# GpSimd makes the scan inputs of two states in sixteen, and the state ring has five buffers instead of six

### What is the reference?

```python
def step(h, inp):
    d_t, B_t, C_t, x_t = inp
    dA = jnp.exp(d_t[..., None] * A)
    h = h * dA + d_t[..., None] * B_t[:, None, :] * x_t[..., None]
    y_t = jnp.sum(h * C_t[:, None, :], axis=-1)
    return (h, y_t)
...
delta = jax.nn.softplus(jnp.einsum('blr,dr->bld', dt_lo, dt_proj_w) + dt_proj_b)
y = y + x * D
y = y * silu(z)
out = jnp.einsum('bld,ed->ble', y, out_proj_w)
```

### What does the change do?

GpSimd makes the inputs of states 4 and 8 of each chunk, one block of 128x512 at a time, in its own order between its products with C, from delta times x and a row of B that a DMA has spread over the partitions. VectorE and TensorE leave out their parts for these two states, B is stored beside C in device memory, and the ring of states has five buffers.

```diff
-    HR, HCR = 6, 4
+    HR, HCR = 5, 4
...
+        ball = pool.sb("B_on_all", [P, BLK])
+        other_inp = pool.sb("state_input_by_pool", [P, C, BLK])
...
+        POOL_STATES = (4, 8)
+        POOL_INPUTS = {n * C - 10: (n, 0) for n in POOL_STATES}
+        POOL_INPUTS.update({n * C - 7: (n, 1) for n in POOL_STATES})
+        POOL_INPUTS.update({n * C - 5: (n, 2) for n in POOL_STATES})
+        POOL_INPUTS.update({n * C - 3: (n, 3) for n in POOL_STATES})
+        B_LEAD = 4
+
+        def pool_steps(step):
+
+            return step // S * len(POOL_STATES) + sum(n < step % S for n in POOL_STATES)
+
+        def dve_steps(step):
+            return step - pool_steps(step)
...
-                        sp.dma_start(c_rows[ch * S:ch * S + S, :], raw_bc[S:2 * S, ch % 2, :]).then_inc(s_cr, 16)
+                        sp.dma_start(bc_rows[ch * 2 * S:(ch + 1) * 2 * S, :], raw_bc[:, ch % 2, :]).then_inc(s_cr, 16)
...
+                    if n + B_LEAD in POOL_STATES:
+                        if pool_steps(step + B_LEAD):
+                            sp.wait_ge(s_di, pool_steps(step + B_LEAD) * C)
+                        at += B_LEAD
+                        sp.dma_start(ball[:, :], bc_rows[at:at + 1, :].broadcast_to([P, BLK])).then_inc(s_Bs, 16)
...
+                    if j in POOL_INPUTS:
+                        n, c = POOL_INPUTS[j]
+                        if c == 0:
+                            pl.wait_ge(s_Bs, (pool_steps(ch * S + n) + 1) * 16)
+                            pl.wait_ge(s_dx, 2 * ch + 2)
+                        pl.tensor_tensor(other_inp[:, c, :], dx[:, ch % 2, c, :], ball[:, :], ALU.mult).then_inc(s_di, 1)
                     pl.wait_ge(s_h, g + 1)
...
-                        if j % C == C - 1 and j < U - 1 and step + 2 < CHS * S:
+                        if j % C == C - 1 and j < U - 1 and step + 2 < CHS * S and (step + 2) % S not in POOL_STATES:
                             b_on_all(step + 2)
...
-                    if c == 0:
-                        dve.wait_ge(s_db, step + 1)
+                    if step % S in POOL_STATES:
+                        dve.wait_ge(s_di, pool_steps(step) * C + c + 1)
+                    elif c == 0:
+                        dve.wait_ge(s_db, dve_steps(step) + 1)
...
+                    fresh = other_inp[:, c, :] if step % S in POOL_STATES else inp[:, step % 2, c, :]
+                    dve.tensor_tensor_scan(h[:, g % HR, :], decay_bank(g)[:, :], fresh, first,
...
-                    if j % C == 2 and j < U - 2:
+                    if j % C == 2 and j < U - 2 and j // C + 1 not in POOL_STATES:
                         state_inputs(g // C + 1)
```

More of the change, by code:

```diff
@@ L61, in clear_sems @@
     def clear_sems(self):
+        if not self.sems:
+            return
         self.nc.gpsimd.sem_clear(range(self.sems[0].num, self.sems[-1].num + 1))
@@ L2089, in mamba @@
         CB = 3
-        c_rows = nc.dram_tensor("mamba_C_rows", (CHS * S, BLK), F32).ap()
+        bc_rows = nc.dram_tensor("mamba_BC_rows", (CHS * 2 * S, BLK), F32).ap()
         call = pool.sb("C_on_all", [P, CB, BLK])
+        ball = pool.sb("B_on_all", [P, BLK])
+        other_inp = pool.sb("state_input_by_pool", [P, C, BLK])
         last = pool.sb("last_state", [P, C, S])
@@ L2121, in mamba @@
         s_Cs = [pool.sem(f"C_{i}_on_all") for i in range(CB)]
-        s_cr = pool.sem("C_rows_stored")
+        s_cr = pool.sem("BC_rows_stored")
+        s_Bs, s_di = pool.sem("B_in_sbuf"), pool.sem("input_by_pool")
         s_db, s_dA, s_h = pool.sem("input_ready"), pool.sem("decay_ready"), pool.sem("state_ready")
@@ L2196, in _ @@
                         sp.wait_ge(s_hc, (step - CB + 1) * C)
+                    at = ch * 2 * S + n
                     sp.dma_start(call[:, step % CB, :],
-                                 c_rows[step:step + 1, :].broadcast_to([P, BLK])).then_inc(s_Cs[step % CB], 16)
+                                 bc_rows[at + S:at + S + 1, :].broadcast_to([P, BLK])).then_inc(s_Cs[step % CB], 16)
+                    if n + B_LEAD in POOL_STATES:
[3 more added lines that the diff above has]
+                        sp.dma_start(ball[:, :], bc_rows[at:at + 1, :].broadcast_to([P, BLK])).then_inc(s_Bs, 16)
             @block.gpsimd
@@ L2301, in b_on_all @@
                     if step:
-                        pe.wait_ge(s_db, step)
+                        pe.wait_ge(s_db, dve_steps(step))
                     pe.matmul(bankBC[:, :], pick[:, n:n + 1].broadcast_to([6 * S, P]), bc3[:, ch % 2, :], start=True, stop=True).then_inc(s_B, 1)
@@ L2475, in take_dt @@
                     if k >= 2:
-                        act.wait_ge(s_db, (k - 1) * S)
+                        act.wait_ge(s_db, dve_steps((k - 1) * S))
                     act.copy(dtl[0:DTR, :], bank[2 * S:ROWS, :]).then_inc(s_dl, 1)
@@ L2497, in take_abs @@
                     if k >= 2 and c == 0:
-                        act.wait_ge(s_db, (k - 1) * S)
+                        act.wait_ge(s_db, dve_steps((k - 1) * S))
+                        act.wait_ge(s_di, pool_steps((k - 1) * S) * C)
                     act.activation(e[:, c, :], bank[:, :], ACT.Abs).then_inc(s_ab, 1)
@@ L2689, in state_inputs @@
                     ch = step // S
-                    dve.wait_ge(s_B, step + 1)
+                    dve.wait_ge(s_B, dve_steps(step) + 1)
                     if step % S == 0:
@@ L2707, in scan @@
                     first = last[:, c, j // C:j // C + 1] if ch % NCH else 0.0
-                    dve.tensor_tensor_scan(h[:, g % HR, :], decay_bank(g)[:, :], inp[:, step % 2, c, :], first,
+                    fresh = other_inp[:, c, :] if step % S in POOL_STATES else inp[:, step % 2, c, :]
+                    dve.tensor_tensor_scan(h[:, g % HR, :], decay_bank(g)[:, :], fresh, first,
                                            ALU.mult, ALU.add).then_inc(s_h, 1)
```

### What did one profiled run look like?

The page is one execution under the profiler, slowest core; times in us unless marked ns, Lnnn a source line. Parts: engine busy times, 40 slices in busy tenths (PEclk is TensorE's granted clock), DMA queues, the critical chain, the costliest instruction groups (busy, mean ns, idle before and its releaser), DMA issues. The chain is left out here.

```text
span 2370.3 us, 35560 instructions
## 1 busy us (share of the span) xinstructions
PE 2153.3 (91%) x11892; PEld 1645.8 (69%) x11892; DVE 1725.2 (73%) x3386; ACT 1124.5 (47%) x2208; POOL 1167.4 (49%) x1035
## 2 busy tenths in 40 slices
PE   7999879999999999999979999899797989968898
PEld 5787768888888888888867778678332434323687
DVE  6454367777776767677766553677999999999776
ACT  5333255555555555555534332331565555644431
POOL 2222265666565656566522222252178787867342
PEclk9999989999999999999989999999799999899999
DMA  3000110000000000000020000100110111110101
GB/s 112 1 1 1 35 30 1 4 12 4 8 4 13 10 2 1 1 1 1 2 76 1 1 1 1 31 25 1 49 36 32 36 37 36 32 36 27 36 21 36
DMA packets 35512, 46.94 MB, mean 20 GB/s; under 512 B 6833, under 2 KB 24497, under 8 KB 35330
## 3 DMA queue, kind: packets, MB, share of 16 engines
q1 hardware_dynamic: 35330, 44.65, 6.1%
HBM read 42.41 MB, written 2.23 MB: 19 GB/s over the span
## 5 line engine op out<-in xcount | busy, mean ns | idle before, releaser
L2246 POOL TENSOR_TENSOR mamba_state_times_C<-mamba_state,mamba_C_on_all 128x512 f32<-128x512 f32 x256 | 342.3, 1359 | 129.3 <-DVE mamba_state L2708 91.4
L1650 POOL TENSOR_SCALAR attn_prob<-attn_prob,attn_inv_row_sum,attn_step_gate 128x256 f32<-128x256 f32 (+7 forms) x256 | 211.7, 828 | 253.4 <-DVE attn_inv_row_sum L1974 251.1
L103 POOL TENSOR_TENSOR gffn_hiddenT_lo<-gffn_gate_up,gffn_hiddenT_hi 128x512 fp32r<-128x512 f32 x88 | 114.5, 1301 | 395.1 <-ACT gffn_hiddenT_hi L858 394.6
L1878 ACT CAST attn_probT_hi<-banks 128x512 fp32r<-128x512 f32 (+3 forms) x384 | 172.4, 484 | 236.4 <-PE banks L1767 236.4
L2318 PE MATMUL banks<-mamba_state_times_C,all_ident 128*128 128x512 f32 x512 | 267.5, 638 | 10.8 <-POOL mamba_state_times_C L2246 9.8
L2542 ACT ACTIVATE banks<-mamba_delta,mamba_A 128x512 f32<-128x512 f32 x244 | 168.0, 690 | 175.9 <-DVE mamba_state L2708 175.3
L103 DVE TENSOR_TENSOR attn_probT_lo<-banks,attn_probT_hi 128x512 fp32r<-128x512 f32 (+3 forms) x384 | 200.2, 549 | 58.7 <-ACT attn_probT_hi L1878 57.0
L1967 DVE TENSOR_REDUCE attn_row_max<-banks 128x1 f32<-128x256 f32 (+7 forms) x256 | 192.3, 751 | 66.1 <-PE banks L1758 65.7
L1870 ACT ACTIVATE attn_prob<-banks,attn_minus_max 128x256 f32<-128x256 f32 (+7 forms) x256 | 192.5, 752 | 38.9 <-DVE attn_minus_max L1969 38.6
L2318 PEld LDWEIGHTS banks<-mamba_state_times_C,all_ident 128*128 128x128 f32 x512 | 98.1, 200 | 146.4 <-issue 88.3
L107 PE MATMUL banks<-attn_probT_hi,attn_v_hi 128*128 128x256 f32 (+1 forms) x640 | 184.6, 288 | 15.5 <-DVE attn_probT_lo L103 15.5
(11 more groups left out here) (412 smaller groups left out, 6481.0 us busy)
## 6 DMA issues: line engine op xcount, KB each, us to landing
mamba_C_on_all<-mamba_C_rows SPq DMA_DIRECT2D x64, 256.0 KB, 3.2
rffn_w<-in_f_w SPq DMA_DIRECT2D x16, 256.0 KB, 2.8
gffn_raw_w<-in_f_gate_proj_w SPq DMA_DIRECT2D x2, 1408.0 KB, 6.7
gffn_raw_w<-in_f_up_proj_w SPq DMA_DIRECT2D x2, 1408.0 KB, 9.7
gffn_raw_w<-in_f_down_proj_w SPq DMA_DIRECT2D x2, 1408.0 KB, 7.1
all_x<-in_x SPq DMA_DIRECT2D x4, 512.0 KB, 11.2
attn_wq<-in_at_wq SPq DMA_DIRECT2D x4, 512.0 KB, 3.8
attn_wo<-in_at_wo SPq DMA_DIRECT2D x4, 512.0 KB, 3.9
```

The costliest lines, as they stand in the source:

```text
L103: return eng.tensor_tensor(lo, value, hi.bitcast(F32), ALU.subtract)
L1650: pl.tensor_scalar(pr, pr, rden[:, n:n + 1], step_gate[:, b, i, h:h + 1], ALU.mult, ALU.mult).then_inc(s_sp, 1)
L1878: act.copy(pT.hi[:, lo:lo + width, i % TB * P:(i % TB + 1) * P], turn[part % 2][:, 0:width * P].rearrange("p (j q) -> p j q", j=width)).th ...
L2246: pl.tensor_tensor(hc[:, g % HCR, :], h[:, g % HR, :], call[:, g // C % CB, :], ALU.mult).then_inc(s_hc, 1)
```

### How long did it take before?

| what | value |
|---|---|
| time, median of three | 2377.51 us |
| profiled execution: time, span | 2372.04 us, 2370.3 us |
| scan stage, from the first scan to the last product with C | about 1705 to 2187 us of the span |
| busy from 1705 to 2190 us (485 us): TensorE | 423.82 us |
| VectorE | 473.18 us |
| ScalarE | 270.72 us |
| GpSimd | 363.26 us |
| granted TensorE clock in its four parts | 0.93, 0.97, 0.93, 0.93 |

### What was predicted before the run?

The prediction took VectorE to set the scan stage's pace: 4 x 2.26 + 1 x 2.26 + 3 x 0.75 = 13.6 us saved, less about 2 us for small waits, gave 11.5 us and 2366 us, range 2358 to 2375.

### What happened to the run time?

About level: a run takes 0.25% less time than it did.

The changed kernel takes 2369.80 us, the median of 20 runs, against 2375.28 us for 20 runs of the kernel before on the same chips: a ratio of 0.9975, with a 95% interval of 0.9965 to 0.9985. That is 5.5 us less, and by the interval between 3.6 and 8.3 us (2375.28 x 0.0015 and x 0.0035).

What follows compares the result with a forecast made beforehand.

Steps and rivals of the forecast that it cites:

- What bounds the stage: Scan stage: VectorE sets the pace; ScalarE's decays are its largest waits, 8.6 us in all; GpSimd has slack on average.
- state 4 counted in full: First moved state in each of four chunks: the whole input saved each time, 4 x 2.26 us.
- State 8: Second moved state: 2.26 us saved in one chunk, a third (0.75 us) in each of three preparing another, with slow scans.
- 2.8 us: At a moved state: GpSimd needs about 12.7 us, VectorE's eight scans about 9.9 us, so GpSimd falls some 2.8 us behind.
- 2 us of small waits: Scan stage: about 2 us taken off the saving for waits on the fifth buffer and on decays.
- The way to a slower kernel: GpSimd becomes the pacer around both states, its added 40.5 us all on the path: about 2400 us; slower 0.08.

### Why the direction was right and half of the gain was missing

The kernel became 5.5 us faster (0.9975, interval 0.9965 to 0.9985), where 11.5 us and 2366 us were forecast, and 2369.80 us were measured.

**What bounds the stage.** I took VectorE for the engine that sets the pace. On average it is, but not at state 4. From the input of step 3 to that of step 5, TensorE had no idle time in the first three chunks, neither before (first four lines) nor after (last four), and only in the fourth, which prepares no other, was it busy for 10.00 of 13.79 us and 8.20 of 11.60 us:

```profile
core 0: us, PE busy (x) PEld busy (x) DVE busy (x) ACT busy (x) POOL busy (x), PEclk, DMA share, GB/s
1722.36:1738.33 15.97, 15.97 (x39) 7.02 (x38) 13.62 (x11) 9.91 (x27) 12.18 (x11) 1.00 0.17 50
1847.67:1861.81 14.14, 14.14 (x35) 6.26 (x34) 13.97 (x11) 7.62 (x12) 10.33 (x10) 1.00 0.16 54
1969.32:1983.94 14.62, 14.62 (x36) 6.45 (x35) 13.53 (x12) 8.48 (x21) 10.82 (x10) 1.00 0.17 55
2094.08:2107.87 13.79, 10.00 (x22) 3.12 (x20) 13.79 (x12) 5.54 (x8) 10.81 (x10) 1.00 0.16 52
...
1730.29:1744.67 14.38, 14.38 (x35) 6.36 (x34) 11.33 (x10) 10.08 (x27) 14.35 (x13) 1.00 0.19 62
1853.45:1867.49 14.04, 14.04 (x34) 6.17 (x33) 11.82 (x11) 7.63 (x12) 14.01 (x13) 1.00 0.19 65
1974.96:1989.42 14.46, 14.46 (x35) 6.35 (x34) 11.34 (x10) 8.49 (x21) 14.43 (x13) 1.00 0.22 62
2097.03:2108.63 11.60, 8.20 (x17) 2.21 (x15) 11.60 (x11) 5.55 (x8) 11.60 (x10) 1.00 0.17 57
```

In the fourth chunk the stretch with state 4 shrank by 2.19 us, nearly the 2.26 us of one input. In the first three VectorE was busy for 11.3 to 11.8 us of 14.0 to 14.5 us after the change and waited for the rest. GpSimd had next to no idle time there either, but none in the fourth chunk, where the gain came. A full TensorE does not hold VectorE by itself (from step 7 to step 9 of the second chunk it was busy for 14.86 of 14.86 us before, and VectorE did not wait); it does where a decay stands on ScalarE behind the copy of what TensorE has yet to finish.

**The step that failed: state 4 counted in full.** The sum had 4 x 2.26 us for it. The four stretches shrank by 1.59, 0.10, 0.16 and 2.19 us, 4.0 us in sum. In the three preparing chunks VectorE came to scan 18 early and waited 2.45, 2.21 and 2.44 us for its decay (0.98, 0.17 and 0.41 us before), which stands on ScalarE behind the copy of a convolution that TensorE had not finished; in the second chunk ScalarE's wait for it was 2.47 us. I had looked for ScalarE's lumps of work at the second state and not at the first, and had not weighed TensorE's load at either. When only state 4 was moved, ScalarE took that convolution two scans later and TensorE made the next one two scans later, the waits over 2 us went, and the stretch gave 6.7 us in place of 4.2 us; but the time did not fall with it (ratio 0.9984 against 0.9967), since the stretch from step 7 to step 10 became 3.6 us longer behind the convolution that now ended later. That TensorE's own work sets the length there is read from these runs and the trace; no run took the convolution off TensorE.

The 1.59 us of the first chunk are not shown to be the change's. With state 4's input on VectorE this stretch varied with the granted clock of TensorE from step 1 to step 2 (1.00 is 2.4 GHz, 0.50 is 1.2 GHz): after 0.57 to 0.58 it took 15.97, 15.98 and 15.97 us in three executions, after 1.00 it took 14.39 us. The change had 14.38 us after 0.74. Compared at a like clock, with state 4 on GpSimd the stretch took 12.75 and 12.76 us in place of 14.39 us in the first chunk (after 1.00), 14.04 us in place of 14.03 to 14.20 us in the second (0.75 to 0.77) and 14.46 us in place of 14.60 and 14.62 us in the third (0.74 and 0.75). With the 2.19 us of the fourth chunk that is again about 4 us in sum, though the executions at a like clock are in part of other kernels: five buffers alone, only one of the two states moved, or state 8's inputs made earlier.

**State 8: the mechanism was named, its size was not.** I counted a third of the saving in three chunks and all of it in the last, 4.5 us. The stretch with state 8 became 0.76, 0.02 and 0.79 us longer and in the last chunk 1.50 us shorter: nothing in sum. With state 8 alone moved, the kernel kept its time (0.9993, 0.9974 to 1.0012), and the last chunk gained nothing either (14.82 us in place of 14.86 us). I had tied the slow scans to the three chunks that prepare another, without a reason: before the change the two scans on decays made ahead in this stretch took 3.50 us together in the second chunk and 3.50 us in the fourth as well. The 12 scans that read both the decay and the input from SBUF took 26.4 us in place of 20.0 us, one of them 4.58 us: GpSimd, late by its four extra products (3.5 us at that scan; I had worked out 2.8 us), then has C products to make one after the other, and the scan is not done until they are. With only state 8 moved and its four products made four to five scans earlier, these scans took 21.2 us and the stretch gave 5.3 us. The Trainium skill has the rule behind it in its page "SBUF — State Buffer", section "Who interferes with whom": a VectorE instruction with two SBUF inputs contends with a GpSimd instruction that reads SBUF; the ports that the two engines share are an exclusive lock, and the order of issue decides which of the two blocks. The trace agrees, and goes beyond one instruction: the scan of 4.58 us, 1.2 us of which is its own work, was held through the rest of four products in a row (4.95 us). The Trainium skill's page "Perfetto Trace Analysis", section "Optimizing Scalar/DVE Operations", warns that moving work between these two engines might not help for that reason; here it cost VectorE's scans nothing where they read the decay from PSUM (1273 ns on average for such a scan with GpSimd's input, 1267 ns with VectorE's).

**The fifth buffer.** I took it as part of 2 us of small waits. With five buffers and nothing else the kernel took 2375.49 us (1.0005, 0.9992 to 1.0018), and VectorE waited for no product; in the change it did not either. With only state 4 moved, and with both states moved and state 8's inputs made earlier, one wait of 1.5 us is put down to a product, but it ended 0.09 us after ScalarE's decay of that scan, and the product had been ready 2 us before.

**The way to a slower kernel.** GpSimd did not become the pacer: it took on 40.8 us, and its idle time before the C products fell by 43.7 us, from 129.3 to 85.6 us.

The main cause of the measured outcome, then: 18.1 us were taken off VectorE, and in the two stretches where they lay only 4.0 us came out (3.7 us of them in the last chunk). Of the 14.1 us that are missing, 7.2 us went at state 8 into the eight scans with two SBUF operands that lie in its stretch (21.3 us in place of 14.1 us), held by GpSimd's products. VectorE's waits for ScalarE's decays, the longest of them behind the copy of a convolution that TensorE had not finished, took 4.8 us more at state 4 (8.4 us in place of 3.6 us in the four stretches) and 1.3 us at state 8. That is 13.3 us. The 4.0 us lie within the measured 3.6 to 8.3 us.

The time of 2369.80 us lies in the range of 2358 to 2375 us that was forecast, but the sum behind it held about twice the gain that came, and its largest term, 9.0 us for state 4, more than twice what came there. The profiled execution of the change was 8.3 us shorter in the scan stage; that the other 4.3 us belong to the change is not shown, since an execution with only the buffers changed was 4.3 us shorter too, at a timed ratio of 1.0005. Of these, 1.8 us lie in steps 13 and 14 of the third chunk, where the granted clock of steps 12 and 13 was 0.53 and 0.56 before and 0.81 and 0.95 after.

### What carries over to other kernels?

When work is taken off the engine that sets the pace, ask at the very place how far the next engine stands behind it: a wait of 0.2 us before the change said nothing about the 2.2 us after it, while the copy in ScalarE's queue just there, and a TensorE without idle time behind that copy, did. Work given to GpSimd should be early enough that GpSimd is not running through a backlog when VectorE comes to an instruction with two SBUF operands. Cut the stage at repeating marks, chunk by chunk, and compare the chunk that lacks the other engines' jobs with those that have them: it shows what the saving is worth without rivals. Put the granted clock beside each stretch before a difference of 1 or 2 us between two executions is put down to an edit. When a wait is put down to an engine, look when that engine had finished: here two kinds of waits had other causes than the view named.

### What was not expected of the hardware?

A scan with both operands in SBUF, of about 1.2 us by itself, was held to 4.58 us by GpSimd products that followed one another without a gap; where GpSimd was less far behind, two such scans took 2.06 and 2.23 us and GpSimd's products were the ones that became longer (five products in 8.04 us in place of 6.25 us):

```profile
1764.62 8.04 POOL L2276 TENSOR_TENSOR mamba_state_times_C<-mamba_state,mamba_C_on_all 128x512 f32<-128x512 f32 x5 [0.37 <-PE banks L2348]
```

This row is GpSimd's timeline of state 8 alone with early inputs, in the first chunk; five products without such a scan beside them took 6.25 us in the change, at state 4 of the second chunk:

```profile
1862.17 6.25 POOL L2276 TENSOR_TENSOR mamba_state_times_C<-mamba_state,mamba_C_on_all 128x512 f32<-128x512 f32 x5
```
